# Reordering a five-engine program: input transfers, constants, and every engine's list of steps (8 cores, 64x64 images of 256 channels)

## Chip, cores and metric

One Trainium2 chip, 8 cores. Each core runs the same program on its own image of a batch of 8; the cores don't talk to each other. The metric is the device time of the slowest core in microseconds.

## What is computed

The reference, cut to what matters (x is 8 x 256 x 64 x 64, f32):

```python
x = x + conv3x3_mean(ln_over_channels(x, eps=1e-6))      # depthwise, all taps 1/9, zero padding
t = to_tokens(x)                                         # 8 x 4096 x 256
n = (t - mean) / sqrt(var + 1e-5)                        # per token, over 256 channels
# of n: mark, add and sub flags (columns 0..2 > 0.5), three nibbles (first column > 0.5
# of 16, at 16, 32 and 48), two operator columns (65, 66)
x_ge = those as 80 features at positions 0 and 1
y_add = W2a @ relu(W1a @ relu(W0a @ x_ge + b0a) + b1a) + b2a        # and y_sub with Ws, bs
y = y_add where add, y_sub where sub
out = n; out[64:80] += 2 * onehot(clip(round(y[0, 50]))); out[72:88] += ...; out[80] += carry
x = from_tokens(t + out)
```

## The kernel before

A core holds its image with 128 partitions (64 rows, even and odd columns) and 32 slots of 256 channels, `x1`; `xin` is the same image shifted by one column for its upper half, with 33 slots. Both are loaded from memory (9.2 MB with the constants), 4.2 MB are stored. SP issues every transfer, in the order of its program, on one queue.

**Input side, chunks A (0-5, 5-9, 9-17, 17-25, 25-33 of `xin`).** DVE takes statistics of two slots at a time (`x_statistics`, L428), ACT a square root of the chunk's variances (`in_root_of`, L885), DVE some small steps on 128x4 to 128x8 numbers that sharpen the root and give gain and shift (`in_variance` L462 to `in_shift` L491), and DVE, ACT or POOL normalise slot by slot in place (`norm`: L262 for DVE and POOL, L896 for ACT).

**Convolution, 16 groups of two slots (`convolve`).** The first `F32_GROUPS` multiply a band matrix with the normalised slots in f32 (L1081). The later ones take the slots as a high and a low f16 half, which `high` (ACT, L902) and `low` (POOL or DVE, L276) make for the slots of a `SPLITS` entry (L1086). `add_convolution` (DVE, L438) adds the result to `x1`; a group waits until the addition two groups before it has read its PSUM bank.

**Token side, chunks B (0-6, 6-14, 14-22, 22-28, 28-32 of `x1`).** DVE takes statistics again (`x1_statistics`, L443), ACT a root (`out_root_of`, L891), DVE the small steps (`out_variance` L497 to `out_gain`, whose last is `shift`, L530), the comparisons (`marks` L536), and the nibbles (`ranks`, `first_marks`). POOL turns these into 128 features per token (`operators`, `features`; L299 to L342, the last two being the `feat` multiplications). PE transposes them (`features_in`, L1102), ACT copies them out (`features_out`, L923), PE runs three layers for four quarters q of a chunk (`layer1` L1117, `layer2` L1128, `layer2_rest` L1137, `layer3` L1147 and L1152) with ACT's relus between them (`hidden1` L932, `hidden2` L939, `hidden2_rest` L946). DVE transposes the result (`token_major`, L558), and DVE or POOL add digits and carry to `x1` (`result`), after `scale_out` (ACT L912, DVE and POOL L285) has applied gain and shift. SP stores each chunk as an upper (`store_upper`, waits for `scale_out`) and a lower half of the channels (`store_lower`, waits for `result`), L380.

**Order.** There is no scheduler on the chip: each engine's block is a list of calls written out by hand and runs in that order; semaphores hold a step until what it needs is there, and whatever stands behind it on that engine is held too. The constants: `cst` (a 128-column identity, 48 ranks and 16 numbers in f32, 96 KB), converted to bf16 by ACT at L863 and L864 (`convert_constants`); `weights` (370 KB), from which ACT (`weights_first`, `weights_second`, `weights_third`) and POOL (`weights_rest`, `weights_last`) make bf16 parts in a chain that goes to and fro; `band` and `bandf`, the band matrix in f16 and f32. PE begins with 40 multiplications of a blank tile.

Of the kernel before, what the change touches and what calls it, by code (L numbers as in the profile page):

```python
# [36 lines left out]
F32_GROUPS = 9  # L37
SPLITS = ((18, 21), (21, 25), (25, 29), (29, 33))
# [83 lines left out]
def build(nc, xin_d, x_d, weights_d, cst_d, band_d, bandf_d, out_d):  # L122
    with ExitStack() as ctx:
# [14 lines left out]
        identb = sb("identb", [P, P], BF16)  # L138
        rankb = sb("rankb", [P, 3 * NIB], BF16)
# [130 lines left out]
        def low(eng, i):  # L270
# [83 lines left out]
        def _(sp):  # L354
# [9 lines left out]
            awaited = list(range(N_OUT))  # L364
            for i, (lo, hi) in enumerate(LOADS):
                load_in(i)
                if i == 2:
# [950 lines left out]
```

## Time and profile before

| | |
|---|---|
| runs | 83.92, 84.08 (median), 84.6 us |
| profiled execution | 84.96 us |
| its span on the slowest core (core 5) | 83.2 us |
| spans of the other cores | 81.9 to 83.1 us; granted clock 0.962 (core 1) and 0.961 (core 5), the others 0.977 to 0.990 |
| busy on core 5 | PE 69.0 us (83%), DVE 59.6 (72%), ACT 57.3 (69%), POOL 40.0 (48%) |
| read, written | 9.19 MB, 4.19 MB |

The span runs from the first to the last instruction of core 5; what lies outside it (84.96 - 83.2 = 1.76 us) belongs to the program's start and end. Times in the rows are microseconds from the span's start. A busy share is a mean over stages with different limits, so the stages are read one by one.

### The profile page before, as it was taken

Reading aid. Unit: us, or ns where it says so; the run is one execution under the profiler, and the core shown is the slowest. Engines: PE = TensorE matmul, PEld = TensorE weight load, DVE = VectorE, ACT = ScalarE, POOL = GpSimd, SP = SyncE. Lnnn points to the kernel's source line nnn. Section 1 sums busy time; section 2 is a strip of 40 time slices with the busy share of each in tenths; the row PEclk is TensorE's granted clock in tenths of the full one; section 3 lists DMA queues with packets and bytes.
Section 4 is the critical chain, followed back from the end, with each engine's and each line's share of the span. In section 5 each row is a group of like instructions: output and inputs, shape, how many; then the busy total and the mean of one; then the engine's idle time right before and its main releaser. Section 6 shows DMA issues by size and latency. Waiting matters only on the chain.

```text
span 83.2 us, 1332 instructions; the slowest of 8 cores (81.9 to 83.2 us)
## 1 busy us (share of the span) xinstructions
PE 69.0 (83%) x356; PEld 31.1 (37%) x356; DVE 59.6 (72%) x186; ACT 57.3 (69%) x121; POOL 40.0 (48%) x116
## 2 busy tenths in 40 slices
PE   4999972999948599969988899969999999999200
PEld 1344421344223043434345343336452553666100
DVE  1124991786996999999995799987899919610650
ACT  6000229340299699999997999969899986897300
POOL 7200000211000469964899436948817888538800
PEclk9999999659999999999999999999999999999975
DMA  1969999999999995000600000000000099998175
GB/s 12 255 105 279 315 309 310 333 347 309 327 335 358 304 277 222 30 12 0 189 0 0 0 0 4 0 0 0 8 0 0 4 271 282 288 283 260 59 227 167
DMA packets 10519, 13.47 MB, mean 162 GB/s; under 512 B 400, under 2 KB 8976, under 8 KB 9872
## 3 DMA queue, kind: packets, MB, share of 16 engines
q1 hardware_dynamic: 10512, 13.39, 54.0%
q8 instruction: 3, 0.05, 0.2%
q14 instruction: 4, 0.03, 0.1%
HBM read 9.19 MB, written 4.19 MB: 161 GB/s over the span
## 4 chain that ended last, share of the span: by engine, by line
PE 34%; DVE 21%; POOL 13%; DMA 11%; ACT 8%; issue 6%; SPq 3%; POOLq 0%; DVEq 0%
DMA consts<-cst 11%; PE ps L1128 10%; PE ps L1081 6%; ACT xin L896 5%; POOL feat L342 4%; DVE out_stat L443 4%; PE ps L1152 4%; PE ps L1147 3%; DVE x L438 3%; DVE in_stat L428 3%; PE ps L1137 3%; PE ps L1117 3%; PE ps L1086 2%; DVE g L536 2%; DVE nlo L276 1%
## 5 line engine op out<-in xcount | busy, mean ns | idle before, releaser
L1081 PE MATMUL ps<-xin,bandf 128*128 128x512 f32 x36 | 18.4, 656 | 4.6 <-ACT xin L896 3.6
L1128 PE MATMUL ps<-h,wsb 128*128 128x384 f32 (+2 forms) x40 | 17.2, 527 | 0.0
L428 DVE BATCH_NORM_STATS2 in_stat<-xin 128x6 f32<-128x512 f32 x17 | 11.1, 690 | 7.8 <-DMA xin<-xoff 7.7
L896 ACT ACTIVATE xin<-xin,norm_shift,norm_gain 128x256 f32<-128x256 f32 x25 | 13.2, 590 | 4.4 <-DVE norm_shift L491 4.4
L912 ACT ACTIVATE x<-x,shift,gain 128x256 f32<-128x256 f32 x24 | 13.0, 597 | 0.0
L1081 PEld LDWEIGHTS ps<-xin,bandf 128*128 128x128 f32 x36 | 7.0, 206 | 14.8 <-issue 11.9
L438 DVE TENSOR_TENSOR x<-ps,x 128x512 f32<-128x512 f32 x16 | 10.8, 676 | 2.4 <-PE ps L1086 1.3
L1061 PE MATMUL ps<-blank 128*128 128x512 bf16 x40 | 10.7, 436 | 1.2 <-DVE blank L412 1.2
L939 ACT ACTIVATE h<-ps 128x384 f32<-128x384 f32 (+2 forms) x20 | 10.3, 513 | 1.6 <-PE ps L1128 1.2
L443 DVE BATCH_NORM_STATS2 out_stat<-x 128x6 f32<-128x512 f32 x16 | 10.8, 690 | 0.0
L932 ACT ACTIVATE h<-ps 128x384 f32<-128x384 f32 (+2 forms) x20 | 9.3, 505 | 0.2
L299 POOL TENSOR_TENSOR ut<-x,out_stat 128x12 f32<-128x12 f32 (+2 forms) x5 | 1.5, 291 | 15.9 <-DVE shift L530 15.9
L885 ACT ACTIVATE in_root<-in_stat,eps 128x8 f32<-128x8 f32 (+2 forms) x5 | 1.5, 297 | 10.0 <-DVE in_stat L428 10.0
L1128 PEld LDWEIGHTS ps<-h,wsb 128*128 128x128 f32 x40 | 6.6, 190 | 4.4 <-issue 3.9
L1061 PEld LDWEIGHTS ps<-blank 128*128 128x128 bf16 x40 | 4.3, 109 | 7.1 <-issue 2.5
L558 DVE STREAM_TRANSPOSE yt<-ps 128x192 f32<-128x192 f32 (+2 forms) x5 | 1.9, 388 | 6.9 <-PE ps L1152 6.9
L342 POOL TENSOR_TENSOR feat<-val,msk 128x198 bf16<-128x198 bf16 (+2 forms) x10 | 6.3, 657 | 0.4
L774 POOL TENSOR_TENSOR w_rest<-wsb,w 128x256 f32<-128x256 f32 x1 | 0.7, 669 | 11.7 <-ACT w L869 11.7
L1117 PE MATMUL ps<-featT,w 128*128 128x192 bf16 (+2 forms) x40 | 5.7, 253 | 0.5 <-ACT featT L923 0.3
L1086 PE MATMUL ps<-nhi,band 128*128 128x512 f16 x14 | 5.3, 379 | 0.9 <-DVE x L438 0.9
L1117 PEld LDWEIGHTS ps<-featT,w 128*128 128x128 bf16 x40 | 3.2, 98 | 6.0 <-issue 2.2
L1086 PE MATMUL ps<-nlo,band 128*128 128x512 f16 x14 | 5.3, 379 | 0.0
(89 smaller groups left out, 110.2 us busy)
## 6 DMA issues: line engine op xcount, KB each, us to landing
xin<-xoff SPq DMA_DIRECT2D x3, 1024.0 KB, 14.8
x<-x SPq DMA_DIRECT2D x2, 1024.0 KB, 19.3
out<-x SPq DMA_DIRECT2D x4, 512.0 KB, 4.2
x<-x SPq DMA_DIRECT2D x2, 768.0 KB, 18.4
out<-x SPq DMA_DIRECT2D x4, 384.0 KB, 2.9
xin<-xoff SPq DMA_DIRECT2D x1, 512.0 KB, 7.2
x<-x SPq DMA_DIRECT2D x1, 512.0 KB, 24.0
out<-x SPq DMA_DIRECT2D x2, 256.0 KB, 2.4
```

The lines of the kernel that those rows point to most:

```text
L342: ins = eng.tensor_tensor(by_part[:, :, 0:PARTS, m * NV:(m + 1) * NV], over(val[:, lo:hi, :].unsqueeze(2), shape), over(mask, shape), ALU. ...
L428: in_st.count(v.bn_stats(in_stat[:, j:j + 2, :].rearrange("p w n -> p (w n)"), xin[:, j:j + 2, :].rearrange("p w c -> p c w")))
L438: v.tensor_tensor(cols, ps[:, BANK_CONV + gr % 2, :].rearrange("p (w c) -> p w c", w=GROUP), cols, ALU.add).then_inc(x1_done, 1)
L443: out_st.count(v.bn_stats(out_stat[:, gr * GROUP:(gr + 1) * GROUP, :].rearrange("p w n -> p (w n)"), x1[:, gr * GROUP:(gr + 1) * GROUP, :] ...
L896: eng.activation(xin[:, j, :], xin[:, j, :], ACT.Identity, bias=norm_shift[:, j:j + 1], scale=norm_gain[:, j:j + 1]).then_inc(n_ready[piec ...
L912: ins = eng.activation(x1[:, k, :], x1[:, k, :], ACT.Identity, bias=shift[:, k:k + 1], scale=gain[:, k:k + 1])
L939: act.activation(h2[:, q, 0:width_of(b)], ps[:, BANK_L2 + q % 2, 0:width_of(b)], ACT.Relu).then_inc(h2_ready, 1)
L1061: pe.matmul(ps[:, BANK_Y, :], blank[:, 0:P], blank[:, :], start=True, stop=True)
L1081: ins = pe.matmul(bank, bandf[:, i, :], xin[:, k + i:k + i + GROUP, :], start=i == 0, stop=i == 1)
L1086: ins = pe.matmul(bank, band[:, i, :], src[:, k + i:k + i + GROUP, :], start=n == 0, stop=n == 3)
L1117: ins = pe.matmul(ps[:, BANK_L1 + q % 2, m * half:(m + 1) * half], w1[:, m, :], featT[:, at:at + half], start=True, stop=True)
L1128: pe.matmul(ps[:, BANK_L2 + q % 2, 0:width_of(b)], w2[:, 0:MAIN], h1[:, q, 0:width_of(b)], start=True, stop=True).then_inc(l2_done, 1)
```

## The change

1. SP issues the loads in another order. The identity and the ranks come as bf16 pairs in a tile of their own (`halves`, 44 KB), so ACT no longer converts them; `cst` keeps 16 numbers (8 KB) and comes late.
2. The small steps drop the variance: quotient and deviation take scale and epsilon into three-operand steps (one step less per chunk, input and output).
3. `norm` on DVE and POOL multiplies and adds (gain, shift) instead of subtracting and multiplying (mean, gain), and waits for the shift.
4. `features_out`, `hidden1` and `hidden2` exist for DVE too, with one semaphore for each quarter.
5. `F32_GROUPS` is 7 instead of 9, and `SPLITS` has a fifth entry for slots 14 to 16.
6. The lists of DVE, ACT, POOL, PE and the stores are in another order, and some steps change their engine.

```diff
-F32_GROUPS = 9
-SPLITS = ((18, 21), (21, 25), (25, 29), (29, 33))
+F32_GROUPS = 7
+SPLITS = ((14, 17), (17, 21), (21, 25), (25, 29), (29, 33))
 SPLIT_LO = SPLITS[0][0]
...
-        identb = sb("identb", [P, P], BF16)
-        rankb = sb("rankb", [P, 3 * NIB], BF16)
+        halves = sb("halves", [P, (P + 3 * NIB) // 2], F32)
+        identb = halves[:, 0:P // 2].bitcast(BF16)
+        rankb = halves[:, P // 2:(P + 3 * NIB) // 2].bitcast(BF16)
...
         def norm(eng, j):
 
-            eng.wait_ge(in_gain_ready, chunk_of(j) + 1)
-            eng.tensor_scalar(xin[:, j, :], xin[:, j, :], in_stat[:, j, 1:2], norm_gain[:, j:j + 1], ALU.subtract,
-                              ALU.mult).then_inc(n_ready[piece_of(j)], 1)
+            eng.wait_ge(norm_ready, chunk_of(j) + 1)
+            eng.tensor_scalar(xin[:, j, :], xin[:, j, :], norm_gain[:, j:j + 1], norm_shift[:, j:j + 1], ALU.mult,
+                              ALU.add).then_inc(n_ready[piece_of(j)], 1)
 
...
+        def hidden1(eng, b, q):
+            eng.wait_ge(l1_done, QUADS * b + q + 1)
+            if b:
+                eng.wait_ge(l2r_done, b)
+                eng.wait_ge(l2_done, QUADS * (b - 1) + q + 1)
+            eng.tensor_scalar(h1[:, q, 0:width_of(b)], ps[:, BANK_L1 + q % 2, 0:width_of(b)], 0.0, 0.0, ALU.max,
+                              ALU.max).then_inc(h1_ready[q], 1)
+
...
-            awaited = list(range(N_OUT))
-            for i, (lo, hi) in enumerate(LOADS):
-                load_in(i)
-                if i == 2:
-                    sp.dma_start(bandf[:, :, :], bandf_d).then_inc(bandf_loaded, 16)
-                    sp.dma_start(weights[:, :], weights_d).then_inc(w_loaded, 16)
-                    sp.dma_start(cst[:, :], cst_d).then_inc(cst_loaded, 16)
-                if i == 4:
-                    sp.dma_start(band[:, :, :], band_d).then_inc(band_loaded, 16)
-                while awaited and i >= 2 and B_CHUNKS[awaited[0]][1] <= lo:
-                    load_out(awaited.pop(0))
-            for b in awaited:
+            load_in(0)
+            load_in(1)
+            sp.dma_start(bandf[:, :, :], bandf_d).then_inc(bandf_loaded, 16)
+            load_in(2)
+            load_out(0)
+            load_in(3)
+            load_in(4)
+            sp.dma_start(weights[:, :], weights_d).then_inc(w_loaded, 16)
+            load_out(1)
+            sp.dma_start(halves[:, :], halves_d).then_inc(halves_loaded, 16)
+            sp.dma_start(band[:, :, :], band_d).then_inc(band_loaded, 16)
+            load_in(5)
+            sp.dma_start(cst[:, :], cst_d).then_inc(cst_loaded, 16)
+            for b in range(2, N_OUT):
                 load_out(b)
 
...
+            store_upper(1)
+            store_lower(1)
             store_upper(0)
+            store_upper(2)
             store_upper(3)
-            store_upper(1)
-            store_upper(2)
-            store_lower(1)
+            store_lower(0)
             store_lower(2)
-            store_lower(0)
             store_upper(4)
...
             def in_quotient(a):
                 cols = slice(*A_CHUNKS[a])
-                after("in_variance", a)
+                in_st.wait(in_stats_by[a])
                 after("in_root_inverse", a)
                 q = in_quotient_of[:, cols]
-                step(v.tensor_tensor(q, q, in_var[:, cols], ALU.mult), "in_quotient", a)
+                step(v.scalar_tensor_tensor(q, in_stat[:, cols, 2], C * EPS_IN, q, ALU.add, ALU.mult), "in_quotient", a)
             def in_deviation(a):
                 cols = slice(*A_CHUNKS[a])
                 after("in_quotient", a)
-                step(v.tensor_tensor(in_sd[:, cols], in_quotient_of[:, cols], in_root[:, cols], ALU.add), "in_deviation",
-                     a)
+                step(v.scalar_tensor_tensor(in_sd[:, cols], in_quotient_of[:, cols], QUARTER * VAR_SCALE / C,
+                                            in_root[:, cols], ALU.mult, ALU.add), "in_deviation", a)
...
```

The new lists, written short (engine arguments left out, `norm 9 10` for `norm(act, 9)` and `norm(act, 10)`, "..." where an end that matters less is left out):

```
DVE:
x_statistics 0,0 0,2 0,3; in_root_inverse 0; in_quotient 0; in_deviation 0; in_gain 0; in_shift 0; x_statistics 1,5 1,7; in_root_inverse 1; in_quotient 1; norm 0 1; in_deviation 1; in_gain 1; in_shift 1; norm 3 6 5 7; add_convolution 0; x_statistics 2,15 2,13 2,11 2,9; add_convolution 1; in_root_inverse 2; x_statistics 3,23; in_quotient 2; x_statistics 3,19; in_deviation 2; x_statistics 3,17; in_gain 2; add_convolution 2; in_shift 2; x1_statistics 0; x_statistics 3,21; x1_statistics 1 2; in_root_inverse 3; in_quotient 3; out_root_inverse 0; in_deviation 3; out_quotient 0; in_gain 3; out_deviation 0; in_shift 3; out_threshold 0; marks 0; out_gain 0; ranks 0; add_convolution 3 4; first_marks 0; x1_statistics 3; x_statistics 4,25 4,31 4,29; x1_statistics 4; add_convolution 5 6; x_statistics 4,27; x1_statistics 5 6; in_root_inverse 4; low 2; out_root_inverse 1; in_quotient 4; out_quotient 1; in_deviation 4; out_deviation 1; in_gain 4; out_threshold 1; marks 1; in_shift 4; out_gain 1; add_convolution 7; ranks 1; add_convolution 8; first_marks 1; add_convolution 9; x1_statistics 7; add_convolution 10; x1_statistics 8 9; add_convolution 11; x1_statistics 10 11; out_root_inverse 2; out_quotient 2; low 4; out_deviation 2; out_threshold 2; marks 2; out_gain 2; ranks 2; add_convolution 12; first_marks 2; add_convolution 13; x1_statistics 12; token_major 0; x1_statistics 13; out_root_inverse 3; add_convolution 14; out_quotient 3; out_deviation 3; out_threshold 3; out_gain 3; marks 3; ranks 3; x1_statistics 14; add_convolution 15; first_marks 3; x1_statistics 15; scale_out 13; out_root_inverse 4; out_quotient 4; token_major 1; out_deviation 4; out_threshold 4; marks 4; out_gain 4; chosen 1; ranks 4; scale_out 4; first_marks 4; digits 1; result 1; scale_out 12 8; token_major 2 ...
POOL, behind its memsets:
norm 2; weights_rest ; norm 11; weights_last ; norm 13 12; operators 0; features 0; low 0 1; norm 32; operators 1; features 1; low 3; operators 2; features 2 ...
ACT:
in_root_of 0; norm 4; in_root_of 1; norm 8; in_root_of 2; weights_first ; weights_second ; norm 9 10; in_root_of 3; norm 14; out_root_of 0; norm 16; weights_third ; norm 15 17 18 23 24 20 22 19; high 0 1; norm 21; features_out 0; high 2; hidden1 0,0; in_root_of 4; hidden1 0,1 0,2; out_root_of 1; hidden2 0,0; hidden1 0,3; hidden2 0,1; scale_out 0; norm 31 25; hidden2 0,2; norm 28 27 26 29; high 3; hidden2_rest 0; norm 30; hidden2 0,3; high 4; out_root_of 2; features_out 1; scale_out 5; hidden1 1,0 1,1; scale_out 3 10; hidden1 1,2; hidden2 1,0; hidden1 1,3; out_root_of 3; hidden2 1,1; scale_out 9; hidden2 1,2; features_out 2; hidden2_rest 1; hidden2 1,3; hidden1 2,0 2,1; out_root_of 4; scale_out 6; hidden1 2,2 2,3; hidden2 2,0; scale_out 2; features_out 3; hidden2 2,1 2,2; hidden2_rest 2; hidden1 3,0 3,1; hidden2 2,3; scale_out 1; hidden1 3,2 3,3; scale_out 7; hidden2 3,0 3,1; scale_out 11; features_out 4; hidden2_rest 3; hidden2 3,2 3,3; hidden1 4,0; scale_out 15; hidden1 4,1 4,2; hidden2 4,0; hidden1 4,3; hidden2 4,1 4,2; hidden2_rest 4; hidden2 4,3; scale_out 14
PE, behind convolve 6:
features_in 0; layer1 0,0 0,1; convolve 7; layer1 0,2; layer2 0,0; layer1 0,3; layer2 0,1; convolve 8; layer2_rest 0; layer2 0,2; convolve 9 10 11; layer2 0,3; features_in 1; layer3 0; convolve 12; layer1 1,0 1,1; convolve 13; layer1 1,2; layer2 1,0 1,1; layer1 1,3; convolve 14 15; layer2 1,2; features_in 2; layer2_rest 1; layer2 1,3; layer1 2,0 2,1; layer3 1 ...
```

## Rows read from the trace of the kernel before

**Rows 1.** Stages: length; busy us of PE, PEld, DVE, ACT, POOL; clock; DMA share; GB/s.

```profile
15.08:48.88 33.80, 29.49 (x118) 12.64 (x117) 30.53 (x88) 26.27 (x56) 16.12 (x37) 0.95 0.56 183
48.88:54.98 6.10, 5.43 (x21) 1.62 (x19) 5.93 (x14) 6.04 (x12) 5.00 (x15) 1.00 0.01 1
54.98:77.50 22.52, 22.45 (x178) 12.10 (x178) 14.29 (x52) 19.67 (x43) 14.59 (x53) 1.00 0.45 130
77.50:83.20 5.70, 0.00 (x0) 0.00 (x0) 2.51 (x11) 0.24 (x1) 1.42 (x4) 0.73 0.55 161
```

**Rows 2.** DVE in order of time: start, length, step, [idle before <-releaser].

```profile
19.53 0.69 DVE L438 TENSOR_TENSOR x<-ps,x 128x512 f32<-128x512 f32 x1 [1.05 <-PE ps L1081]
...
46.50 1.22 DVE L276 TENSOR_TENSOR nlo<-xin,nhi 128x1024 f16<-128x1024 f32 x1 [0.51 <-ACT nhi L902]
...
53.21 1.21 DVE L276 TENSOR_TENSOR nlo<-xin,nhi 128x1024 f16<-128x1024 f32 x1
```

**Rows 3.** SP in order of time: two issues of loads.

```profile
2.57 0.43 SPq L369 DMA_DIRECT2D wsb<-w  x1
...
5.95 0.76 SPq L357 DMA_DIRECT2D xin<-xoff  x1
```

**Rows 4.** DMA issues: count, KB each, median us from issue to landing.

```profile
xin<-xoff SPq DMA_DIRECT2D x3, 1024.0 KB, 14.8
...
wsb<-w SPq DMA_DIRECT2D x1, 370.0 KB, 8.7
```

**Rows 5.** The chain that ended last: start, length, step.

```profile
3.04 9.00 DMA consts<-cst
...
22.35 2.57 ACT xin L896 x5
...
31.47 0.59 DVE x L438
...
33.88 1.81 DVE in_stat L428 x3
...
45.31 1.07 ACT nhi L902
...
48.81 0.08 DVE shift L530
...
55.59 1.73 PE ps L1086 x8
...
62.22 0.91 PE ps L1128 x2
...
63.14 1.00 PE ps L1137 x8
```

**Rows 6.** PE in order of time, columns as in rows 2.

```profile
14.13 8.80 PE L1081 MATMUL ps<-xin,bandf 128*128 128x512 f32 x16 [2.26 <-ACT xin L896]
...
29.23 3.67 PE L1081 MATMUL ps<-xin,bandf 128*128 128x512 f32 x8 [1.02 <-DVE x L438]
```

**Rows 7.** POOL in order of time, columns as in rows 2.

```profile
14.37 0.67 POOL L774 TENSOR_TENSOR w_rest<-wsb,w 128x256 f32<-128x256 f32 x1 [11.67 <-ACT w L869]
...
32.88 3.73 POOL L276 TENSOR_TENSOR nlo<-xin,nhi 128x768 f16<-128x768 f32 x2
38.26 0.27 POOL L299 TENSOR_TENSOR ut<-x,out_stat 128x16 f32<-128x16 f32 x1 [1.65 <-DVE shift L530]
...
41.64 1.23 POOL L342 TENSOR_TENSOR feat<-val,msk 128x264 bf16<-128x264 bf16 x2
42.86 1.21 POOL L285 TENSOR_SCALAR x<-x,gain,shift 128x256 f32<-128x256 f32 x2
44.06 2.56 POOL L262 TENSOR_SCALAR xin<-xin,in_stat,norm_gain 128x256 f32<-128x256 f32 x2
...
50.33 0.22 POOL L313 TENSOR_TENSOR xres<-u,val 128x16 f32<-128x16 f32 x1 [0.47 <-POOL msk L308]
...
52.63 2.29 POOL L342 TENSOR_TENSOR feat<-val,msk 128x264 bf16<-128x264 bf16 x2
```

**Rows 8.** Two stretches, columns as in rows 1.

```profile
15.40:18.60 3.20, 3.20 (x5) 1.34 (x4) 3.06 (x7) 0.96 (x3) 0.30 (x1) 0.50 0.98 346
70.00:75.00 5.00, 5.00 (x51) 2.79 (x50) 2.30 (x8) 4.53 (x12) 2.56 (x7) 1.00 0.99 285
```

More of the change, by code:

```diff
@@ L983, in _ @@
+            norm(act, 15)
+            norm(act, 17)
+            norm(act, 18)
+            norm(act, 23)
+            norm(act, 24)
+            norm(act, 20)
+            norm(act, 22)
+            norm(act, 19)
+            high(act, 0)
+            high(act, 1)
+            norm(act, 21)
+            features_out(act, 0)
+            high(act, 2)
+            hidden1(act, 0, 0)
+            in_root_of(4)
+            hidden1(act, 0, 1)
+            hidden1(act, 0, 2)
             out_root_of(1)
+            hidden2(act, 0, 0)
@@ L1036, in _ @@
-            hidden1(3, 3)
-            scale_out(act, 10)
-            hidden2(3, 0)
-            hidden2(3, 1)
-            hidden2(3, 2)
-            features_out(4)
+            norm(act, 31)
+            norm(act, 25)
+            hidden2(act, 0, 2)
+            norm(act, 28)
+            norm(act, 27)
+            norm(act, 26)
+            norm(act, 29)
+            high(act, 3)
+            hidden2_rest(0)
+            norm(act, 30)
+            hidden2(act, 0, 3)
+            high(act, 4)
@@ new lines, in _ @@
+            out_root_of(2)
+            features_out(act, 1)
+            scale_out(act, 5)
+            hidden1(act, 1, 0)
+            hidden1(act, 1, 1)
+            scale_out(act, 3)
+            scale_out(act, 10)
+            hidden1(act, 1, 2)
+            hidden2(act, 1, 0)
+            hidden1(act, 1, 3)
+            out_root_of(3)
+            hidden2(act, 1, 1)
+            scale_out(act, 9)
+            hidden2(act, 1, 2)
+            features_out(act, 2)
+            hidden2_rest(1)
@@ new lines, in _ @@
+            hidden2(act, 1, 3)
+            hidden1(act, 2, 0)
+            hidden1(act, 2, 1)
+            out_root_of(4)
+            scale_out(act, 6)
+            hidden1(act, 2, 2)
+            hidden1(act, 2, 3)
+            hidden2(act, 2, 0)
+            scale_out(act, 2)
+            features_out(act, 3)
+            hidden2(act, 2, 1)
+            hidden2(act, 2, 2)
+            hidden2_rest(2)
+            hidden1(act, 3, 0)
+            hidden1(act, 3, 1)
+            hidden2(act, 2, 3)
@@ L1042, in _ @@
+            scale_out(act, 1)
+            hidden1(act, 3, 2)
+            hidden1(act, 3, 3)
+            scale_out(act, 7)
+            hidden2(act, 3, 0)
+            hidden2(act, 3, 1)
+            scale_out(act, 11)
+            features_out(act, 4)
             hidden2_rest(3)
-            hidden2(3, 3)
-            hidden1(4, 0)
-            hidden1(4, 1)
+            hidden2(act, 3, 2)
+            hidden2(act, 3, 3)
+            hidden1(act, 4, 0)
             scale_out(act, 15)
-            hidden1(4, 2)
@@ L1131, in layer2_rest @@
             def layer2_rest(b):
-                pe.wait_ge(h1_ready, QUADS * (b + 1))
+                for q in range(QUADS):
+                    pe.wait_ge(h1_ready[q], b + 1)
                 if b:
@@ L1215, in _ @@
             features_in(4)
+            layer2_rest(3)
             layer2(3, 2)
-            layer2_rest(3)
             layer2(3, 3)
```

376 lines of the change are left out of this document (153 added, 223 removed).

## Prediction

> **What bounds the kernel now.** I read the stages first, then the chain of waits backwards, then what each engine stood idle for. By stage [rows 1], no engine fills the first 15 us, which wait for input. From 15.08 to 48.88 DVE is busy 30.53 of 33.80 us: it sets the pace, with 3.27 us idle. From 48.88 to 54.98 the path is POOL's: it builds the features of the third output chunk. From 54.98 to 77.50 PE is busy 22.45 of 22.52 us, and the last 5.70 us are the result of the last chunk and its store. So time can leave at three places: DVE's idle, POOL's six microseconds, and the PE work left behind `features_in(2)`.
>
> DVE's idle has names [rows 2]: 1.05 us for a convolution (PE), 0.51 us in which `low(v, 2)` waits for ACT's `high`, which waits for POOL's normalisation of slot 29; the rest are shorter waits of both kinds and gaps between dependent small steps.
>
> **Loads.** Between the landing of the constants (3.04 + 9.00 = 12.04 [rows 5]) and that of the fifth load of xin (issued 5.95, landed 14.8 us later, 20.75 [rows 3, 4]; 14.8 is the middle one of three loads of that size) lie 2.88 MB: 331 GB/s. In the new order the first two loads stand as they did; bandf (0.13 MB) moves ahead of the third, which lands some 0.7 us later, at about 9.5 by my estimate. x of chunk 0 moves ahead of xin's 9 to 16, the weights behind xin's 17 to 24. The sum of bytes up to the weights is that of before up to xin's 17 to 24, less the constants, which took about 0.75 us (weights 2.57 + 8.7 = 11.27 [rows 3, 4], constants 12.04). So xin 9 to 16 lands at 15.1, 17 to 24 at 18.2 (20.75 before), the weights at 20.0 (11.27 before), x of chunk 1 at 23.2, the halves at 23.5, xin 25 to 32 at 26.9. Only the weights come late. The end of all loads hardly moves (0.05 MB less), and by the timetable below nothing waits for it.
>
> **DVE up to the third chunk's shift.** Unit costs [rows 2, 5]: statistics 0.60, addition of a convolution 0.59, ACT normalisation 0.51, `high` of four slots 1.0, `low` on DVE 1.2, a small step 0.08 to 0.1 (I put 0.2 where it needs the one before).
> From 15.08 on, both lists hold 12 statistics of xin. The new one has one addition less in the stretch (group 0 is added before it; -0.6), one `x1_statistics` more (+0.6), two normalisations less (about -0.7), one `low` more (+1.2, group split 29 to 32), and 6 small steps less (a variance for each of 3 input and 3 output chunks of the stretch; -0.6). The sum is the same to 0.1 us: about 30.5 of work. So what can leave is idle time alone. The variance steps are worth 0.6 and are spent on the extra `low`. It, with a fifth `high`, is the price of two groups fewer in f32, whose convolutions fall from 1.84 us [rows 6] to 0.86 each [rows 5].
>
> I wrote the new order out by hand with these costs. Chunk 0's five steps end at 10.1, chunk 1's at 13.2; slots 0 and 1 are normalised at 12.65, slot 2 on POOL, so the first convolution starts at 12.65 instead of 14.13 [rows 6] (before, ACT stood for the constants, landed at 12.04, ahead of its first normalisation). DVE's queue then runs without a gap: statistics of 9 to 16 from 15.2, additions 0 and 1 in between, those of 17 to 24 at 18.3 to 22.4. ACT: weights at 20.0, `weights_first` to 20.4, POOL's rest (0.67 [rows 7]) to 21.1, `weights_second` to 22.0, slots 9, 10 to 22.9, root to 23.1, slot 14, `out_root(0)` 23.8 to 24.1. DVE is there at 23.65 and waits 0.4. Its shift for chunk 0 ends at 25.6, `marks(0)` included, chunk 1's at 36.5, chunk 2's at 46.75 against 48.88 [rows 5]: **-2.1**. Of the 3.27 us of idle, 1.3 are left: 0.4 there, 0.5 for convolution 9, 0.4 for `out_root(2)`.
> Behind ACT's wait for the weights stand slots 9, 10, 14, 16, both chunks' roots and POOL's rest; this is why convolution 4 starts only at 22.95 after an idle PE from 20.1.
>
> POOL gets slots 2, 11, 12, 13, 32. The same two operations (multiply, add) took 1.21 us for two slots, subtract and multiply 2.56 for two [rows 7]. I take 0.6 each, the row with the new operations; at 1.3 slot 12 is ready at 25.8 instead of 23.8, still at chunk 0's shift, so both ends cost nothing; what hides them is POOL's wait for that shift. POOL's `low` on 25 to 28, some 2.1 us by its others (3.73 for seven slots), ends at 43.8 to 44.4, before shift(2): hidden, and 2.4 us late would show.
>
> **POOL's features of chunk 2.** From the shift (48.89) to the end of the features (54.92) POOL took 6.03 us; chunk 1's same list took 4.61 (38.26 to 42.87) [rows 5, 7]. The multiplications alone took 2.29 against 1.23, while DVE ran `low(v, 3)` for 1.21 us at 53.21 [rows 2]. In the new order that `low` is POOL's own, earlier, and DVE's last `low` ends at 45.5, before POOL starts. Bounds: 0 if the length has another cause, -1.5 if the stall of `xres` (0.47) goes too; I take **-1.0**, the multiplications at chunk 1's row.
> The Trainium skill (GPSIMD Engine Reference, Key points) says that GpSimd shares its SBUF interfaces with VectorE and contends with VectorE instructions that have two SBUF inputs, which `low` has; the trace agrees with 2.29 beside 1.23 us. By it the sum is the one with -1.0, without it the one with 0. It also speaks against the change: POOL's `low(1)` now lies beside DVE's `low(2)` and would end 1.1 us later, near 35.2.
>
> **PE behind `features_in(2)`.** Convolutions 14 and 15 (1.73) go ahead of it; `layer2_rest(1)` (1.00) and one `layer2(1, 3)` (0.9) come behind [rows 5]: **+0.15**. Were PE's hole ahead of it too small, `features_in(2)` would start late; by hand `layer2(1, 2)` ends at 51.75, the features at 51.5 to 52.
>
> **ACT beside it.** ACT was busy 19.67 of these 22.52 us [rows 1]. Behind `hidden2(2, 0)` the new list has six groups of `scale_out` (two slots each, the operation and shape of a normalisation, so 1.0 a group) where four stood: +2.0 us against some 2.9 idle. Bounds 0 and +2.0; by my timetable two relus come late by 0.2 to 0.25 ahead of `layer3`: **+0.4**.
>
> **Clock.** Before, PE stood idle for 2.26 us until 14.13 and then ran at 0.50 granted (1.2 GHz) from 15.40 to 18.60 [rows 6, 8]: 1.6 us of PE work lost, of which DVE saw 1.05 [rows 2]. That fall should go (idle 0.8 instead). But the new hole from 20.1 to 22.95 is longer and may bring it back under convolutions 4 and 5; there DVE has 1.5 us of cover, ACT's copy of the features 0.3. Bounds 0 and +1.6; I take **+0.4**.
>
> **At nothing:** relus "on DVE or ACT": no relu stands in DVE's list, all 40 stay ACT's, so only semaphores are renamed (cover: none needed). Stores: `store_upper(1)` now heads SP's queue and waits for DVE's `scale_out(v, 4)`, by hand 59.5; 4.19 MB at the 285 GB/s of the old burst [rows 8] would end near 75, ahead of the last store. The end from the last layer on keeps its 5.70 us.
>
> **Sum:** -2.1 - 1.0 + 0.15 + 0.4 + 0.4 = -2.15, say -2.1. The profiled execution, 84.96 us with a span of 83.2, would take 82.9. It lies 0.9 above the median of the runs, 84.08, from which I take the same 2.1: **82.0 us**.
>
> **Rivals.** (1) *ACT becomes the bound from 22 to 44.* By hand ACT reaches `out_root(2)` at 43.75, after `high(act, 4)`, and DVE's queue is there at 43.65: every 0.1 us later is lost in full, and at 2.1 the DVE term is gone: -2.15 + 2.1, 84.0 us. For it: five `high` instead of two lie ahead (+2.8). Against it: three normalisations (-1.5), two groups of scaling (-2.0) and the constants' conversion (-0.5) have left that stretch, 1.2 us less in all.
> (2) *Slower: the weights' handshake.* `out_root(0)` and chunk 3's root stand in ACT's queue behind the wait for the weights. Each microsecond after 20.0 is one on DVE's chain. The change turns into a loss at 22.1, past 1% at 23.0; at 23.4 it is +1.25, 85.3 us. For it: three large loads now precede them. Against it: 331 GB/s held over 8.7 us; even the store burst's 285 GB/s would give 21.7.
> (3) *Stores.* Ten stores need 14.7 us at 285 GB/s. With the end 2.1 us earlier the last bytes should land near 80.7, so the queue becomes the end if `store_upper(1)` is released after 66; released at 67.3, 83.3 us. For it: one store in front holds all others. Against it: the steps ahead of `scale_out(v, 4)` on DVE end 6 us before that by hand.
> (4) *Timetable without the two allowances,* and the 0.47 gone: -3.4, 80.7.
>
> **How the numbers follow.** Forecast 0.62 (its own range 80.9 to 83.0), rival 1 0.20, rival 2 0.07, rival 3 0.05, rival 4 0.06. The range from 80.9 to 84.0 leaves out rivals 2 and 4. About 1% is what a measurement here tells from no change: below 83.2 lie the forecast, rival 4 and parts of rivals 1 and 3: 0.74; within 1% the rest of these: 0.18; above 84.9 rival 2 and mishaps of the order: 0.08.
>
> **What would show it.** DVE's `shift` of chunk 2 at 46.8 to 47.4; the third pair of `feat` multiplications at 1.2 us instead of 2.3; `features_in(2)` near 52; `weights_first` near 20.0; no granted clock of 0.5 around 16, perhaps one after 23; PE from there to the last layer within 23.3 us. I am wrong if DVE waits for `out_root(0)` or `out_root(2)` by over a microsecond, if PE shows holes for ACT's relus after 55, or if the last store waits for other stores.

## The result and the profile after

The changed kernel takes 83.66 us (median of 20 runs, 82.28 to 84.51), the kernel before 84.22 us (20 runs, 83.76 to 85.08); the medians are 0.56 us apart. The ratio of comparable executions is 0.9853, 95% interval 0.9804 to 0.9902: 1.5% or 1.24 us faster, where 2.1 us were forecast. The ratio leaves out 16 of the 20 executions of the changed kernel, those over 1.5% above its fastest one or with one die over 1% longer at a lower clock, so it is not that of the two medians. The profiled execution took 83.2 us (span 81.3 us, core 7); the forecast for it was 82.9 us.

First the stages of core 7 of the changed kernel, cut at the same events as [rows 1] and with the same columns:

```profile
15.08:47.78 32.70, 26.74 (x116) 11.70 (x115) 30.82 (x82) 26.02 (x53) 16.90 (x39) 0.90 0.50 165
47.78:52.54 4.76, 4.53 (x17) 1.78 (x16) 4.36 (x12) 4.76 (x12) 3.99 (x15) 1.00 0.00 0
52.54:75.68 23.14, 23.10 (x180) 11.72 (x180) 14.10 (x52) 21.99 (x49) 15.25 (x53) 1.00 0.50 143
75.68:81.30 5.62, 0.00 (x0) 0.00 (x0) 2.61 (x11) 0.15 (x1) 1.01 (x4) 0.73 0.57 163
```

The first stage ends 1.10 us earlier than before (48.88), the second is 1.34 shorter (6.10), the third 0.62 longer (22.52), the last 0.08 shorter (5.70): together -1.90, which is the difference of the spans, 83.2 and 81.3. DVE is as busy as it was (30.82 against 30.53), so idle time left, as forecast. The clock of the first stage is lower than before (0.90 against 0.95), which the forecast had as a possibility alone (+0.4).

The same core in order of time (start, length, engine, line, step, [idle before <-releaser]); these rows answer to the shift in [rows 5], to the last of [rows 7], and to the ends of the second and third stage:

```profile
19.08 0.42 ACT L870 ACTIVATE w<-wsb 128x256 bf16<-128x256 f32 x1 [0.98 <-DMA wsb<-w]
...
32.25 0.69 DVE L462 TENSOR_TENSOR x<-ps,x 128x512 f32<-128x512 f32 x1 [1.10 <-PE ps L1076]
...
44.96 0.20 DVE L515 RECIPROCAL out_quotient<-out_root 128x8 f32<-128x8 f32 x1
...
47.62 0.16 DVE L543 SCALAR_TENSOR_TENSOR shift<-out_stat,rstd 128x8 f32<-128x8 f32 x1
...
51.25 1.23 POOL L364 TENSOR_TENSOR feat<-val,msk 128x264 bf16<-128x264 bf16 x2
...
51.67 0.66 DVE L462 TENSOR_TENSOR x<-ps,x 128x512 f32<-128x512 f32 x1
...
52.54 0.62 PE L1094 MATMUL ps<-halves,feat 128*128 128x128 bf16 x8 [0.23 <-POOL feat L364]
...
75.00 0.64 PE L1146 MATMUL ps<-h,wsb 128*32 128x128 f32 x16
```

POOL's pair of `feat` multiplications takes 1.23 us instead of 2.29, on all eight cores. The weights come at 19.08. DVE's first step on the root of chunk 2 (44.96) has no idle before it. At 32.25 DVE has waited 1.10 us for a convolution. So the steps are those of the forecast, except that `shift` comes at 47.62 and not at 46.75.

Spans and mean granted clock, by core:

```profile
core 1: 80.7 us, clock 0.977
...
core 4: 79.6 us, clock 0.983
...
core 7: 81.3 us, clock 0.939
```

Core 7 is the longest and has the lowest clock. Its PE up to the features of chunk 0, with the columns of [rows 6], and the stretches from 20 to 30 us with those of [rows 1]:

```profile
18.50 1.96 PE L1076 MATMUL ps<-xin,bandf 128*128 128x512 f32 x4 [0.73 <-DVE x L462]
22.37 2.59 PE L1076 MATMUL ps<-xin,bandf 128*128 128x512 f32 x4 [1.92 <-ACT xin L897]
26.67 5.54 PE L1076 MATMUL ps<-xin,bandf 128*128 128x512 f32 x8 [1.71 <-DVE x L462]
```

```profile
20.00:22.00 2.00, 0.45 (x2) 0.00 (x0) 2.00 (x6) 1.60 (x4) 1.08 (x3) 1.00 1.00 341
22.00:24.00 2.00, 1.63 (x4) 0.68 (x4) 1.90 (x6) 1.54 (x5) 1.50 (x3) 0.90 0.97 322
24.00:26.00 2.00, 0.96 (x2) 0.00 (x0) 1.88 (x13) 1.95 (x5) 0.25 (x1) 0.50 1.04 334
...
28.00:30.00 2.00, 2.00 (x3) 0.67 (x2) 2.00 (x5) 2.00 (x4) 1.75 (x7) 0.50 1.03 305
```

PE was idle for 1.92 us behind the wait for ACT's slots, and from about 23.6 to 30.4 it was granted 0.5, which is 1.2 GHz: eight multiplications of convolutions 5 and 6 took 5.54 us where [rows 6] has 3.67. Cores 0, 3 and 6 fell for half as long, cores 1, 2, 4 and 5 not at all. The length of the hole alone does not tell them apart: core 7's 1.92 us is the shortest of the eight at that place, and the four that kept their clock had holes of 2.00 to 2.38 us there. What decides stays open.

What that costs can be read off the eight cores. Between DVE's first statistics of xin 9 to 16, which follow the landing of that load, and its shift of chunk 2 lie 30.70 to 30.80 us on six cores, 30.97 on core 3, and 32.36 on core 7: **1.65 us more** than on a core that kept its clock. DVE's idle time in that stretch is 1.76 us on core 7, with the 1.10 us at 32.25 in it, and 0.43 to 0.54 us on the others. The other executions agree: of the 160 core records of the 20 runs, the 41 with a mean clock below 0.95 have a span of 81.6 us in the mean, the 61 with 0.97 or more 80.1, and 18 of the 20 runs hold at least one of the former.

### The profile page after: what moved, and what is told of

Read it like the earlier page. It is cut to its first block, busy times and chain, and to the rows that moved or that the text cites. A ratio compares the mean times of both kernels' runs of the same rounds, so it can differ in the third digit from the quotient of the medians.

```text
span 81.3 us, 1341 instructions; the slowest of 8 cores (79.5 to 81.3 us)
## 1 busy us (share of the span) xinstructions
PE 68.3 (84%) x356; PEld 31.0 (38%) x356; DVE 59.8 (74%) x178; ACT 56.2 (69%) x117; POOL 39.9 (49%) x118
## 4 chain that ended last, share of the span: by engine, by line
PE 36%; DVE 30%; DMA 15%; issue 5%; POOL 5%; SPq 3%; ACT 2%; DVEq 0%; POOLq 0%
DMA xin<-xoff 15%; PE ps L1120 12%; PE ps L1076 7%; DVE x L462 6%; DVE in_stat L452 5%; DVE out_stat L467 5%; PE ps L1146 4%; PE ps L1130 4%; PE ps L1140 4%; PE ps L1109 3%; DVE nlo L273 3%; PE ps L1094 2%; POOL feat L364 2%; SPq L379 2%; DVE g L549 1%
## 5 line engine op out<-in xcount | busy, mean ns | idle before, releaser
L1076 PE MATMUL ps<-xin,bandf 128*128 128x512 f32 x28 | 15.4, 698 | 4.4 <-DVE x L462 2.4
L897 ACT ACTIVATE xin<-xin,norm_shift,norm_gain 128x256 f32<-128x256 f32 x22 | 11.8, 590 | 2.9 <-DVE norm_shift L509 2.8
L1056 PE MATMUL ps<-blank 128*128 128x512 bf16 x40 | 11.4, 458 | 1.2 <-DVE blank L436 1.2
L1076 PEld LDWEIGHTS ps<-xin,bandf 128*128 128x128 f32 x28 | 5.8, 218 | 13.4 <-issue 10.5
L259 POOL TENSOR_SCALAR xin<-xin,norm_gain,norm_shift 128x256 f32<-128x256 f32 x5 | 2.8, 555 | 10.5 <-DVE norm_shift L509 10.5
L1081 PE MATMUL ps<-nhi,band 128*128 128x512 f16 x18 | 6.8, 379 | 0.0
L1081 PE MATMUL ps<-nlo,band 128*128 128x512 f16 x18 | 6.8, 379 | 0.0
L273 POOL TENSOR_TENSOR nlo<-xin,nhi 128x1024 f16<-128x1024 f32 (+1 forms) x3 | 5.9, 1971 | 0.0
## 6 DMA issues: line engine op xcount, KB each, us to landing
x<-x SPq DMA_DIRECT2D x2, 1024.0 KB, 18.6
x<-x SPq DMA_DIRECT2D x2, 768.0 KB, 15.7
```

The lines of the kernel that those rows point to most:

```text
L897: eng.activation(xin[:, j, :], xin[:, j, :], ACT.Identity, bias=norm_shift[:, j:j + 1], scale=norm_gain[:, j:j + 1]).then_inc(n_ready[piec ...
L1056: pe.matmul(ps[:, BANK_Y, :], blank[:, 0:P], blank[:, :], start=True, stop=True)
L1076: ins = pe.matmul(bank, bandf[:, i, :], xin[:, k + i:k + i + GROUP, :], start=i == 0, stop=i == 1)
L1081: ins = pe.matmul(bank, band[:, i, :], src[:, k + i:k + i + GROUP, :], start=n == 0, stop=n == 3)
```

## The experiments

**Theory:** the mechanisms are those forecast, and what is missing went to the clock under convolutions 4 to 6. **Rivals:** the new list of DVE is worth less than forecast; ACT or the loads have taken over.

**1. The holes filled.** Multiplications of the blank tile, as the warm-up uses them, stand where PE was idle:

```
+            def fill(n):
+                for _ in range(n):
+                    pe.matmul(ps[:, BANK_Y, :], blank[:, 0:P], blank[:, :], start=True, stop=True)
...
             convolve(2)
+            fill(3)
             convolve(3)
+            fill(8)
             convolve(4)
+            fill(7)
             convolve(5)
```

> The changed kernel with 3, 8 and 7 multiplications of the blank tile put into PE's idle time behind convolutions 2, 3 and 4 (their result is never read). Theory: the forecast's clock term was too small; PE's wait for its third to fifth convolution input brings the half clock on one to four cores of each execution, and the slowest core pays 1.3 to 2.5 us. Then no core shows a granted clock of 0.5 between 20 and 32, all spans lie at 79.5 to 80.9, the execution at about 82.3, ratio to before 0.975 to 0.980. Rival: the half clock lies beside other waits and the rest of the forecast is missing elsewhere (DVE, ACT): ratio stays at 0.985 and the spans of the slow cores stay near 81.5 at full clock.

Measured: 82.28 us (82.06 to 82.45, 6 runs), ratio to the kernel before 0.979 (0.9753 to 0.9827). PE and stretches of the slowest core of that kernel, columns as above:

```profile
19.15 1.96 PE L1080 MATMUL ps<-xin,bandf 128*128 128x512 f32 x4 [0.99 <-DVE x L462]
20.94 1.89 PE L1060 MATMUL ps<-blank 128*128 128x512 bf16 x8
23.75 1.98 PE L1080 MATMUL ps<-xin,bandf 128*128 128x512 f32 x4 [0.92 <-ACT xin L897]
25.57 1.67 PE L1060 MATMUL ps<-blank 128*128 128x512 bf16 x7
27.37 3.67 PE L1080 MATMUL ps<-xin,bandf 128*128 128x512 f32 x8
```

```profile
22.00:24.00 2.00, 1.08 (x5) 0.45 (x4) 2.00 (x4) 1.95 (x6) 2.00 (x4) 1.00 0.97 320
24.00:26.00 2.00, 2.00 (x6) 0.72 (x6) 1.74 (x12) 1.95 (x5) 0.15 (x1) 1.00 1.00 322
...
28.00:30.00 2.00, 2.00 (x6) 0.82 (x5) 2.00 (x5) 2.00 (x5) 1.59 (x8) 1.00 1.01 301
```

With holes of 0.99 us or less ahead of these convolutions (one of 1.21 us stays ahead of layer 1) the granted clock stays at 1.00, and the pair of convolutions is back at 3.67 us. The work is that of the changed kernel and 18 multiplications more, yet it is faster than both kernels: by 1.4 us of the changed one's median, by 0.6 us if the ratios of this run and its repeat are compared with the changed kernel's, whose interval touches theirs. It was run again beside three of the kernels below:

> The changed kernel with the filling multiplications once more, as the one against which the three others are read. My theory, that the filling clears the half clock for good and the rest of the change is worth 1.7 us: median 82.1 to 82.5 us, ratio to the kernel before 0.975 to 0.983, no stretch at 0.5 granted clock. The rival, that the first six runs were lucky: some executions at 83 us and more.

82.12 us (82.00 to 82.79), 0.9766 (0.9722 to 0.9809). In the two profiles the shift of chunk 2 comes at 45.82 to 46.86, mean 46.30 of 16 cores, and DVE needs 30.70 to 30.81 us for its stretch on 13 of them, 30.85 to 31.19 on three. So where the clock holds, the shift starts by the forecast 46.75 on 15 of the 16 cores, and at 46.86 on the other.

**2. The kernel before with more warm-up**, so that its half-clock stretch at 15.40 to 18.60 [rows 8] goes:

```
-WARM = 40
+WARM = 46
```

> The kernel before with 46 instead of 40 multiplications of the blank tile at the start of PE's list, so that PE's idle time ahead of the first convolution falls from 2.3 us to about 1. Theory: the kernel before pays for the clock too, but less: cores 1 and 5 of its profile ran at 0.5 from 15.4 to 18.6 and were 0.8 us longer than the others. Without that all spans lie at 81.9 to 82.5, ratio 0.990. With both kernels cleared of the half clock the change is worth 2.2 us or more, the sum of the forecast without its clock term (-2.5). Rival: ratio 1.00, then the two cores were longer for another reason.

Measured: 83.96 us (83.74 to 84.51, 12 runs), 0.998 (0.995 to 1.001). The stretch went, here on core 5:

```profile
16.00:18.00 2.00, 1.18 (x3) 0.19 (x1) 1.04 (x2) 1.03 (x3) 0.67 (x1) 1.00 1.01 335
```

but the time hardly moved: the expectation missed. The profiled execution of before, 84.96 us, was one in which two cores lost their clock; their spans were 83.1 and 83.2 us, those of the six others 81.9 to 82.4. Of the 52 executions of the kernel before that ran beside the experiments, 20 hold a core with a mean clock below 0.965, with a median of 84.40 us; the 32 others have 83.95. So the clock was worth 0.8 us (83.2 against 82.4) in the execution that I had read, and 0.2 us of the median, which the interval here does not tell from nothing. With both kernels at full clock the change is worth 83.96 - 82.2 = 1.76 us. The shift of chunk 2 comes 1.03 us earlier (mean of eight cores 47.33, against 46.30); the second stage gives 1.34, the last 0.08, the third takes 0.62 back: 1.83 in all.

The 1.03 us are what is left of two larger numbers. From DVE's first statistics of xin 9 to 16 to the start of the shift there are 33.09 us in this kernel (mean of eight cores) and 30.79 in the filled one (16 cores): 2.30 less, nearly all of it idle time (2.70 us against 0.46). But these statistics begin at 14.24 in the mean here and at 15.51 there, 1.27 later, because they wait for that load, behind x of chunk 0. Core 3 of this kernel, then core 3 of the filled one:

```profile
14.06 2.51 DVE L428 BATCH_NORM_STATS2 in_stat<-xin 128x6 f32<-128x512 f32 x4 [1.25 <-DMA xin<-xoff]
```

```profile
15.78 1.30 DVE L452 BATCH_NORM_STATS2 in_stat<-xin 128x6 f32<-128x512 f32 x2 [0.48 <-DMA xin<-xoff]
```

Experiment 7 puts x of chunk 0 behind that load, and there they begin at 13.1 to 14.2. So the rival of the loads holds in part.

**3. A second SBUF input beside POOL's multiplications, and a control with one.** Both add 1.2 us of DVE work with results that nobody reads, behind `x1_statistics(13)`, where POOL multiplies the features of chunk 2:

```
             x1_statistics(13)
+            v.wait_ge(lo_ready[4], 1)
+            v.tensor_tensor(spare[:, :, :], xin[:, 29:33, :], nhi[:, 15:19, :], ALU.subtract)
```

```
             x1_statistics(13)
+            v.wait_ge(lo_ready[4], 1)
+            for i in range(2):
+                v.bn_stats(spare_stat[:, i, :], xin[:, 29 + 2 * i:31 + 2 * i, :].rearrange("p w c -> p c w"))
```

> The filled kernel with one more subtraction of two SBUF inputs on DVE (4 slots, f32 less f16, 1.2 us, into a spare tile that nobody reads), put behind the statistics of group 13, so that it runs while POOL multiplies the features of chunk 2. My theory, that the 1.06 us gained there was DVE's low moving away from POOL's multiplications: the pair of feat multiplications goes from 1.23 to about 2.3 us, features_in(2) starts 1.0 us later, the time grows by 1.0 us to 83.3. The rival, that the pair was long in the kernel before for another reason (the list on POOL, the state of the DMA): it stays at 1.23, the time within 0.2 us of the filled kernel.

> Control to the run with the extra subtraction: at the same place two extra statistics of xin (one SBUF input, 0.6 us each) into a spare tile, the same 1.2 us of DVE time. My theory, that only the second SBUF input stalls POOL: feat pair stays at 1.23 us, time 82.2 to 82.5, since DVE has time to spare there. The rival, that any DVE work or DVE's later shift of chunk 3 costs the time: feat longer than 1.3 or the end 0.8 us later, 83.1.

Measured: 83.27 us (82.95 to 83.98), 0.9899 (0.9861 to 0.9937) with two inputs; 82.49 us (82.18 to 83.00), 0.9799 (0.9761 to 0.9837) with one; 82.12 us without either. The slowest core with two inputs:

```profile
51.12 1.20 DVE L737 TENSOR_TENSOR spare<-xin,nhi 128x1024 f16<-128x1024 f32 x1
...
51.26 2.16 POOL L367 TENSOR_TENSOR feat<-val,msk 128x264 bf16<-128x264 bf16 x2
...
53.47 0.62 PE L1103 MATMUL ps<-halves,feat 128*128 128x128 bf16 x8 [0.95 <-POOL feat L367]
```

and with one:

```profile
50.95 1.28 DVE L738 BATCH_NORM_STATS2 spare_stat<-xin 128x6 f32<-128x512 f32 x2
...
51.09 1.23 POOL L367 TENSOR_TENSOR feat<-val,msk 128x264 bf16<-128x264 bf16 x2
```

The pair takes 2.14 to 2.17 us on all eight cores beside the subtraction, and 1.23 beside statistics of the same length; PE stands 0.92 to 0.97 us for it. That is 0.91 to 0.94 of the 1.06 us of the change, put back at will; of the time it is 0.78 us over the control. The control's 0.37 us over the filled kernel lie within the spread of either, so that small part stays open. The control has one SBUF input, but it also writes far less. The changed kernel's own rows fill this gap: beside its pair (51.25 to 52.48) lies DVE's addition at 51.67, which reads one operand from PSUM and one from SBUF and writes 512 columns, and the pair takes 1.23.

**4. The root steps put back:** a separate variance behind each reciprocal, ten in all (shown for the output chunks).

```
+            step(v.tensor_scalar(out_var[:, cols], out_stat[:, cols, 2], QUARTER / C, QUARTER * EPS_OUT, ALU.mult,
+                                 ALU.add), "out_variance", b)
...
-            step(v.scalar_tensor_tensor(q, out_stat[:, cols, 2], C * EPS_OUT, q, ALU.add, ALU.mult), "out_quotient", b)
+            step(v.tensor_tensor(q, q, out_var[:, cols], ALU.mult), "out_quotient", b)
...
```

> The filled kernel with the root step that the change took out put back: a separate variance (multiply and add) behind each root's reciprocal, five for the input and five for the output chunks, as in the kernel before. Six of them lie on DVE between 18 and 46.7 us, where DVE has next to no idle time. My theory, that DVE sets the pace up to the third chunk's shift: six times 0.09 us, shift of chunk 2 0.5 us later, time 82.3 plus 0.5, so 82.8. Rival one, that a step of its own waits for the one before as well and costs 0.2: plus 1.2, 83.5. Rival two, that DVE is not the pace there any more: within 0.2 us of the filled kernel.

Measured: 82.69 us (seven runs, six of them 82.38 to 82.81 with a median of 82.63, one 88.92), 0.9811 (0.9775 to 0.9847); by the six 0.51 us above the filled kernel. DVE's stretch is 31.00 to 31.06 us on seven cores instead of 30.7: +0.3 for six steps, 0.05 each. PE, which in the filled kernel had no idle ahead of the features of chunk 2, now has some:

```profile
24.44 0.19 DVE L488 RECIPROCAL in_quotient<-in_root 128x8 f32<-128x8 f32 x1
24.54 0.13 DVE L493 TENSOR_SCALAR in_var<-in_stat 128x8 f32<-128x8 f32 x1
24.74 0.17 DVE L501 TENSOR_TENSOR in_quotient<-in_quotient,in_var 128x8 f32<-128x8 f32 x1
...
52.09 0.62 PE L1121 MATMUL ps<-halves,feat 128*128 128x128 bf16 x8 [0.17 <-POOL feat L366]
```

Here the step is hidden whole: the quotient starts 0.30 us behind the reciprocal (24.44 to 24.74), and in the filled kernel, without a variance between them, it does so too (24.33 to 24.63 on its core 1). Over the six steps about half is hidden. DVE sets the pace; on its chain the step is worth half of what I took, and what the time adds to that is within the spread of the runs.

**5. The weights one load later**, the price of rival 2:

```
-            sp.dma_start(weights[:, :], weights_d).then_inc(w_loaded, 16)
             load_out(1)
+            sp.dma_start(weights[:, :], weights_d).then_inc(w_loaded, 16)
```

> The filled kernel with one load moved: the weights behind x of chunk 1 (1.05 MB, 3.2 us at 331 GB/s). This prices the rival of the weights' handshake. By it: weights_first near 22.7 instead of 19.5 us, behind it in ACT's queue the normalisations of slots 9 and 10, both roots; out_root(0) near 27.1 instead of 23.9, DVE stands 3.0 us before it, time 82.1 plus 3.0, so 85.1 (84.6 to 86, as TensorE may lose clock in the longer holes). The opposite theory, that ACT and DVE have cover enough: within 0.5 us of the filled kernel.

Measured: 87.21 us (86.62 to 87.42), 1.0309 (1.0237 to 1.0381). Core 1, first in order of time, then by stretch:

```profile
23.55 0.42 ACT L870 ACTIVATE w<-wsb 128x256 bf16<-128x256 f32 x1 [4.94 <-DMA wsb<-w]
...
26.95 0.20 DVE L486 RECIPROCAL in_quotient<-in_root 128x8 f32<-128x8 f32 x1 [2.65 <-ACT in_root L886]
27.63 0.19 DVE L515 RECIPROCAL out_quotient<-out_root 128x6 f32<-128x6 f32 x1 [0.20 <-ACT out_root L892]
```

```profile
24.00:26.00 2.00, 0.00 (x0) 0.00 (x0) 0.30 (x1) 1.21 (x3) 1.96 (x4) 0.87 0.96 322
26.00:28.00 2.00, 1.23 (x2) 0.71 (x3) 0.68 (x5) 2.00 (x6) 0.98 (x2) 0.50 1.04 350
...
30.00:32.00 2.00, 2.00 (x5) 0.59 (x4) 1.66 (x4) 2.00 (x5) 1.60 (x10) 0.50 0.70 282
```

The wait is there with 2.85 us; on top of it PE, with nothing to do from 23 to 26 us, falls to 0.5. `weights_first` starts at 22.94 in the mean of the eight cores, against 19.76 on the 16 of experiment 1: 3.2 us of lateness cost 4.6 (by the ratios) to 5.1 us (by the medians). All eight cores fell; the six that fell for a shorter time have spans of 83.5 to 84.0 us, the two others 85.0 and 85.6, where the filled kernel's have 79.5 to 80.6. So the clock comes on top of the wait; what the shorter fall costs on its own these rows do not separate.

**6. The stores in the old order**, the price of rival 3 (the ten `store_` calls as in the kernel before):

```
-            store_upper(1)
-            store_lower(1)
             store_upper(0)
-            store_upper(2)
             store_upper(3)
-            store_lower(0)
+            store_upper(1)
+            store_upper(2)
+            store_lower(1)
             store_lower(2)
+            store_lower(0)
```

> The filled kernel with the ten stores in the order of the kernel before: the store of the upper halves of chunk 0 stands first, and by the new list its last group is scaled on ACT at 67.3 us. This prices the rival of the stores. By it: nothing is stored before 67.3 us, 4.19 MB at 285 GB/s take 14.7 us, the last bytes land at 82.0 instead of 79.8, time 82.1 plus 2.2, so 84.3. The opposite theory, that the order of the stores is worth nothing: within 0.2 us of the filled kernel.

Measured: 85.25 us (84.76 to 85.52), 1.0111 (1.0059 to 1.0163). Bandwidth in 40 equal parts of 66 to 84 us, on the slowest core, and one group of its store issues:

```profile
GB/s 170 0 18 0 0 97 291 258 303 289 248 311 282 269 304 282 266 271 279 289 241 304 295 267 311 289 271 315 264 310 288 283 303 289 292 97 22 6 0 0
...
out<-x SPq DMA_DIRECT2D x4, 512.0 KB, 7.3
```

The first store goes out at 63.96, not 67.3, but the second waits for ACT's last scaling of chunk 3, and from 68.3 on 3.8 MB flow at some 283 GB/s until 81.7. In the filled kernel they begin at 59.08 (core 3) with gaps between them; the order is worth 3.1 us to it by the medians, 2.9 by the ratios, more than the 2.2 expected.

**7. A further version.** xin 9 to 16 ahead of x of chunk 0, DVE's and ACT's lists fitted to it, fills as needed; the second run mends two holes and a wait that the first showed.

```
             load_in(2)
+            load_in(3)
             load_out(0)
-            load_in(3)
             load_in(4)
...
             norm(act, 9)
             norm(act, 10)
             norm(act, 14)
             weights_first()
             in_root_of(3)
             out_root_of(0)
             norm(act, 16)
             weights_second()
...
+            in_root_of(4)
             high(act, 2)
             hidden1(act, 0, 0)
-            in_root_of(4)
...
             convolve(1)
+            fill(3)
             convolve(2)
             convolve(3)
             convolve(4)
-            fill(12)
+            fill(15)
...
             features_in(0)
+            fill(7)
```

(From `in_root_of(4)` on it is the second run's edit to the first.)

> A further version: x of chunk 0 moves behind xin 9 to 16; DVE takes the four statistics of xin 9 to 16 ahead of the first addition and more work ahead of xin 17 to 24; ACT takes slots 9, 10, 14 and the root of chunk 0 ahead of weights_second, POOL its three slots ahead of the weights' rest; filling multiplications (12) stand behind the fifth convolution alone. In the filled kernel DVE's shift of chunk 2 came 30.7 us after it began the statistics of xin 9 to 16 on every core that waited for that load; so the theory is that this load sets the pace: DVE begins near 13.8 instead of 15.2 to 16.1 us, its idle of 1.1 us (0.4 for a convolution, 0.7 for the load) goes, shift near 45.2, time 82.1 less 0.9, so 81.2. The rival, that the next load (xin 17 to 24) or the weights take over: shift as before, 82.1.

> The further version, mended where its trace showed new waits: TensorE's hole of 1.94 us ahead of layer 1 of chunk 0 (behind which two of its cores went on at 0.5 granted) gets 7 filling multiplications, the holes ahead of the third and the sixth convolution get 3 each, and ACT takes the root of input chunk 4 ahead of the third high part (DVE stood 0.51 us for it). By the theory that only the clock spoilt that version: no stretch at 0.5 on any core, spans from 78.7 to 80.4, time 81.7 (0.4 less than the filled kernel). The rival, that the filling multiplications get into the way of layer 1 and the convolutions: shift of chunk 2 no earlier than 46, time 82.2 or more.

Measured: 83.72 us (82.39 to 84.19), 0.9851 (0.9784 to 0.9918), then 82.44 us (82.05 to 83.22), 0.9821 (0.9773 to 0.987). In the first, core 7 stands before layer 1 and goes on at half clock:

```profile
32.82 0.68 PE L1113 MATMUL ps<-featT,w 128*128 128x192 bf16 x4 [1.96 <-ACT featT L921]
```

```profile
34.00:36.00 2.00, 2.00 (x6) 1.00 (x5) 1.33 (x2) 1.00 (x4) 0.43 (x1) 0.50 0.00 0
```

The second keeps its clock on all cores, and DVE starts on xin 9 to 16 at 13.1 to 14.2 us instead of 14.9 to 16.1, yet the shift comes no earlier (mean 46.40). Core 7 of it shows where part of the gain went:

```profile
24.37 0.70 POOL L783 TENSOR_TENSOR w_last<-w_rest,w_second 128x256 f32<-128x256 f32 x1 [2.16 <-ACT w_second L875]
24.57 0.92 DVE L549 TENSOR_TENSOR g<-x,thr 128x384 bf16<-128x384 f32 x1
...
30.50 3.73 POOL L273 TENSOR_TENSOR nlo<-xin,nhi 128x768 f16<-128x768 f32 x2 [0.48 <-ACT nhi L903]
33.74 1.58 DVE L273 TENSOR_TENSOR nlo<-xin,nhi 128x1024 f16<-128x1024 f32 x1
```

In the filled kernel the same two DVE steps took 0.56, away from POOL's, and 1.27, beside the last 0.2 us of one. The 0.67 us go with POOL's subtractions, which now lie beside them; 0.23 more is a wait for PE. The stretch grew from 30.7 to 32.7 us; 0.6 of it is an addition that now lies within, and about 0.5 has no row of its own and stays open. The rival held: this version is no better than the filled kernel.

## Why the prediction was right, and where it was not

The sign and the range held; the size did not: 1.24 us by the ratio, where 2.1 were forecast.

- **DVE up to the shift, -2.1 (46.75).** The mechanism held and more: DVE's work stayed, its idle time went, to 0.46 us where the forecast left 1.3. The distance did not: at full clock the shift is 1.03 us earlier, as DVE's 2.30 us are met by a start that is 1.27 us later (experiment 2), for which the forecast had no term. It put xin 9 to 16 at 15.1, beside the 15.08 of core 5, which had been one of the two latest of the eight (14.24 to 15.10). Its own loads do not add up to that: with the weights at 20.0 (370 KB, 1.1 us at 331 GB/s) and a load of 3.2 us ahead of them, xin 17 to 24 lands at 18.9 and xin 9 to 16 at 15.7; 15.51 was measured. That 46.75 was reached all the same (46.30 in the mean) is in part luck: the 48.88 it was taken from held about 1.0 us of clock, as the shift started at 48.70 on the two cores that fell and at 47.73 on the six others. Of the small terms, "the variance steps are worth 0.6" was twice too large (0.3).
- **Carrying it over to the median failed.** I noted that the profiled execution lay 0.9 above the median and still took the same 2.1 from the median. Those 0.9 were in good part the loss at 15.4 to 18.6 that my DVE term removed; the median had paid only 0.2 for it (experiment 2).
- **POOL's features, -1.0.** The pair gave 1.06 and the stage 1.34: the 0.47 us stall ahead of `xres` went as well, and the result lies between the -1.0 taken and the bound of -1.5. The cause is shown both ways by experiment 3. The Trainium skill (GPSIMD Engine Reference, Key points) names VectorE instructions with two SBUF inputs as those that contend with GpSimd; 2.16 against 1.23 us agrees. The other use of it in the forecast, POOL's `low(1)` ending 1.1 us late, near 35.2, did not come about: it ended at 33.7 to 34.8, and took 2.14 us on every core. On core 7 it was over before DVE's `low(2)` began; on six others that began 0.2 us before its end, and there DVE's step paid, 1.27 to 1.29 us against 1.22.
- **PE +0.15 and ACT +0.4** behind `features_in(2)`: 0.62 measured for 0.55, but by luck. PE is never idle in that stage, on any of the eight cores, so ACT's late relus measured nothing. The whole is PE's work: the convolutions left 1.72 us, `layer2_rest` and `layer2` brought 1.00 and 1.11, features and layer 3 take 0.24 longer between their starts.
- **Clock, +0.4: the term that was mis-sized.** It measured 1.65 us on one core's chain and 0.6 (ratios) to 1.4 us (medians) of the time. The hole that I saw coming (2.85 us forecast, 1.92 found) did bring the fall back, at its worst with my upper bound. I had put it low because DVE and ACT have cover there; that is true of a short fall (cores 0, 3 and 6 lost 0 to 0.3 us). What I left out is that the time is that of the slowest of eight cores, so that one long fall is enough; without falls, in the filled kernel, it is 82.2 us.
- **At nothing.** The relus stayed ACT's, and the stores hid (experiment 6 shows what they would cost otherwise, 2.9 to 3.1 us).
- **Rivals.** ACT did not become the bound (no idle at 44.96). The weights came at 19.1 to 20.6 us, within reach of the 20.0; but "each microsecond after 20.0 is one" was too kind, 3.2 us cost 4.6 to 5.1.

## What to carry to other kernels

Where every core must finish, price a clock fall by the worst core, not by the mean one: a hole in PE that costs nothing itself can cost 1.65 us behind it, and a handful of blank multiplications in the hole may be the cheapest edit of all (here 0.6 to 1.4 us). Before a difference is carried from one profiled execution to the median, ask whether the thing that is removed is what set that execution apart. Before the idle time that leaves a list is counted as gained, ask when the list's first input lands: here 2.30 us left and 1.27 came back as a later start. When two engines share an interface, moving a step away from one neighbour puts it beside another; look at what it lands on.

## What was not expected of the hardware

- The contention works both ways. Beside DVE's subtraction, which had begun 0.14 us earlier, POOL's pair grew by 0.93 us; beside POOL's subtraction, which had begun 0.20 us earlier, DVE's comparison grew by 0.36 us, and `low` as much (1.58 against 1.22 alone). In each the later one paid, by some 0.13 us less than it overlapped the other (0.93 us of 1.06, 0.36 of 0.50 and of 0.49). The Trainium skill (SBUF — State Buffer, SBUF: two separate sides) has it so: whichever starts first holds the shared ports for its whole instruction, and the other is blocked. These rows agree.
- The same list of instructions, with holes that differ by tenths of a microsecond, kept its clock on four cores and lost it for 6.8 us on another, whose hole of 1.92 us ahead of the fifth convolution was the shortest. With these holes filled (experiment 1; 0.99 us or less ahead of the fourth to sixth convolution on 15 of the 16 profiled cores, 1.33 on one) the mean clock was at least 0.975 on each of 96 core records; the changed kernel's own go down to 0.934.
- POOL's normalisation as multiply and add takes 0.56 us a slot, and took 1.28 as subtract and multiply [rows 7].
